# Gate balancing and token choice of a language-model tower split into two halves and moved into the neighbouring stages

### What is the reference?

```python
h = take(idx2vec, x)                                     # (32, 512, 128)
h = h + gated_delta_net(layernorm(h), ...)               # conv, silu, chunked scan, gate
y = layernorm(h)
# for each sequence: n = 512 tokens, e = 8 experts, m = n // e
def _sinkhorn(logits):
    t = log(clip(logits, 1e-6))
    for _ in range(8):
        t = t - logsumexp(t, axis=-2, keepdims=True)     # over the tokens
        t = t - logsumexp(t, axis=-1, keepdims=True)     # over the experts
    return exp(t)
gates = _sinkhorn(einsum('bhnd,hde->bhne', y, gate_weight))
vals, idx = top_k(swapaxes(gates, -1, -2), m)            # m = 64 tokens for each expert
outputs = einsum('ebhmi,ehio->ebhmo', y[idx], expert_w) * vals
# a token chosen by several experts keeps the last of them (scatter with set)
return h + routed_back
```

### What was edited?

The balancing and choice of the first half (sequences 0 to 15) stand in the tower's program from turn 22 on, as `solve_part`, one or a few steps in each turn; turns 20 to 37 are written out instead of looped. The second half stands between the expert products of sequences 0 to 15, one step behind a chunk. The expert stage is written out and turns over three pairs of banks there, then over four, and VectorE's four steps of one chunk are interleaved with those of the next. The two halves have other tiles. In the convolution the first tap is written to the tile that SiLU later overwrites in place. The second normalization's scaling is done by VectorE in one step per chunk, where ScalarE did it with a bias from VectorE. The places (now 64 for each slot) of nearly all steps of the tower are others.

```diff
-FINE = 16
+FINE = 64
+SOLVE = SEQS // 2 + STAGES - 1          # turn 22
+LATE = SOLVE // RING * RING             # turn 20
+PARTS = (2, 1)
+RUN = 3
...
             for u in range(2 * RING):
-                iteration(*stages(u // RING, u % RING))
-            with loop(engine, 2, SEQS // RING) as i:
+                iteration(None, *stages(u // RING, u % RING))
+            with loop(engine, 2, LATE // RING) as i:
                 for u in range(RING):
-                    iteration(*stages(i, u))
-            for t in range(SEQS, SEQS + STAGES - 1):
-                iteration(*stages(t // RING, t % RING))
+                    iteration(None, *stages(i, u))
+            for t in range(LATE, SEQS + STAGES - 1):
+                iteration(t - SOLVE if t >= SOLVE else None, *stages(t // RING, t % RING))
...
+        def sinkhorn_turn(k, a):
+            it = 2 * k - 3 + a
+            return it if 1 <= k <= 4 and it >= 0 else None
+        def slot_of(g):
+            return g % RUN if g < SEQS // 2 * NC else (3, 1, 2, 0)[g % NC]
...
 # SyncE
+                if k is not None and k >= STAGES + 5:
+                    q = k - STAGES - 5
+                    sp_.wait_ge(s["O_ready"], SEQS - RING + q + 1)
+                    load(q)
+                if k == 0:
+                    for i in range(2):
+                        sp_.wait_ge(lg_stored[i], 16 * (SEQS // 4))
+                    sp_.dma_start(K2[0], logit_d[0:D]).then_inc(k_in[0], 16)
...
 # TensorE
+            def row_sums(h, it):
+                if h and it == 0:
+                    pe.wait_ge(kt_ready[h], PARTS[h])
+                pe.wait_ge(sk[h], 5 + 4 * it + 2)
+                for c in range(NC):
+                    mm = pe.matmul(ROWS[h][:, c * HALF:c * HALF + HALF], K2[h][:, cols(c)], c16[:, h], start=True, stop=True)
+                mm.then_inc(rows_p[h], 1)
...
+            def solve_part(slot, k):
+                for a in range(2):
+                    it = sinkhorn_turn(k, a)
+                    if it is not None and slot == (2 + 4 * a) * FINE + 40:
+                        row_sums(0, it)
+                    if it is not None and slot == (4 + 4 * a) * FINE + 40:
+                        col_sums(0, it)
...
+            def solve_read(slot, k):
+                for a in range(2):
+                    it = sinkhorn_turn(k, a)
+                    if it is not None and slot == (3 + 4 * a) * FINE:
+                        pe.wait_ge(sk[0], 5 + 4 * it + 3)
+                    if it is not None and slot == (5 + 4 * a) * FINE:
+                        pe.wait_ge(sk[0], 5 + 4 * it + 4)
...
+            def solve_between(u):
+                n, c = divmod(u, NC)
+                if u == 4:
+                    pe.wait_ge(s["lg_ready"], SEQS)
+                    turn(1, 0)
+                if 5 <= u < 5 + 2 * (SINKHORN - 1):
+                    (col_sums if (u - 5) % 2 else row_sums)(1, (u - 5) // 2)
+                if u == 5 + 2 * (SINKHORN - 1):
+                    last_rows(1, 0)
+                if u == 55:
+                    higher(1, 0)
+                if u == 57:
+                    turn_back(1, 0)
+            for n in range(SEQS):
+                pe.wait_ge(batch_in[n % RING], 16 * (n // RING + 1))
                 for c in range(NC):
...
+                    u = n * NC + c
+                    if before(u) is not None:
+                        pe.wait_ge(acc_e[3], before(u) + 1)
+                        pe.wait_ge(part_ready, before(u) + 1)
+                    elif u >= RUN:
+                        pe.wait_ge(wt_ready[1], 1)
...
                     mm.then_inc(y_chunk, 1)
+                    solve_between(u)
...
 # ScalarE
-                    act.activation(kT[:, q], conv["k"][:, :], ACT.Silu).then_inc(silu["k"], 1)
+                    act.activation(kT[:, q], kT[:, q], ACT.Silu).then_inc(silu["k"], 1)
...
-                if slot == 145:
-                    act.wait_ge(s["ln2_bias"], n + 1)
-                    for c in range(NC):
-                        a = act.activation(x2[:, c], hall[:, bass.ds(n, 1), c].rearrange("p a d -> p (a d)"), ACT.Identity,
-                                           bias=nb2[:, c:c + 1], scale=rs2[:, c:c + 1])
-                    a.then_inc(s["x2_ready"], 1)
...
 # VectorE
+            def normalize(src, mv, rs, dst, n, rstd_, ready):
+                dve.wait_ge(rstd_, n + 1)
+                for c in range(NC):
+                    a = dve.tensor_scalar(dst[:, c, :], src[:, c], mv[:, c, 0:1], rs[:, c:c + 1],
+                                          ALU.subtract, ALU.mult)
+                a.then_inc(ready, 1)
...
-                if slot == 65:
-                    taps("k", 1, n, (1,))
-                if slot == 69:
-                    taps("k", 1, n, (2,))
-                if slot == 81:
-                    taps("k", 1, n, (3,))
+                if slot == 321:
+                    taps(kT[:, q], "k", 1, n, (1,))
+                if slot == 323:
+                    taps(kT[:, q], "k", 1, n, (2,))
+                if slot == 434:
+                    taps(kT[:, q], "k", 1, n, (3,))
...
+            def top_round(h, r):
+                src = work2[h] if r else K2[h]
+                after(h)
+                link(h, dve.max(top8[:, h], src))
+                after(h)
+                link(h, dve.match_replace(work2[h], top8[:, h], src, -1.0))
...
+            def solve_part(slot, k):
+                for a in range(2):
+                    it = sinkhorn_turn(k, a)
+                    if it is not None and slot == (2 + 4 * a) * FINE + 48:
+                        rows_back(0, it)
+                    if it is not None and slot == (4 + 4 * a) * FINE + 48:
+                        cols_back(0, it)
+                        col_scale(0, it + 1)
...
+                if 6 <= k < 10 and slot == 10 * FINE + 48:
+                    top_round(0, k - 6)
...
+            for u in range(SEQS * NC):
+                n, c = divmod(u, NC)
+                dve.wait_ge(y_chunk, u + 1)
+                if n >= 2 and c == 0:
+                    dve.wait_ge(out_ready, n - 1)
+                expert(u, 0)
+                if u:
+                    expert(u - 1, 2)
+                expert(u, 1)
+                solve_between(u)
+                if u:
+                    expert(u - 1, 3)
+                solve_after(u)
```

More of the change, by code:

```diff
@@ L223, in tower @@
         GATE = D + 2
+        ROWS = (PY[:, 2 * D:2 * D + NC * HALF], CO[:, 0:NC * HALF])
+        COLS = (PY[:, 2 * D:2 * D + HALF], PD[:, 0:HALF])
+        WIDE = (PY[:, 2 * D:4 * D], CO[:, :])
+        LAST = 5 + 4 * (SINKHORN - 1) + 2
+        GATES = [LAST + p + 1 for p in PARTS]
+        MASK = [g + 2 * (TOP // 8) + 1 for g in GATES]
         def chunks(ap):
@@ L353, in _, with store @@
             pipeline(sp_, iteration)
+            def store(n):
+                sp_.wait_ge(out_ready, n + 1)
+                sp_.dma_start(out_d[n:n + 1].rearrange("a (c p) d -> p (a c) d", p=CHUNK),
+                              ob[:, n % 2]).then_inc(out_stored[n % 2], 16)
+            for i in range(2):
+                sp_.wait_ge(lg_stored[i], 16 * (SEQS // 2))
+            sp_.dma_start(K2[1], logit_d[D:2 * D]).then_inc(k_in[1], 16)
             for i in range(2):
                 sp_.wait_ge(x2_stored[i], 16 * (SEQS // 2))
[L356 to L373, removed]
+            for n in range(SEQS):
+                if n + RING < SEQS:
                     sp_.wait_ge(y_chunk, n * NC + NC)
[L375 to L378, removed]
+                    load(n + RING)
+                store(n)
             for p in range(2):
@@ L489, in _ @@
             pipeline(pool, iteration)
-            def add(n, q, j):
-                p = q % 2
-                pool.wait_ge(part_ready, n * 2 + 2)
+            for n in range(SEQS):
+                p = n % 2
+                pool.wait_ge(part_ready, n * NC + NC)
                 pool.tensor_tensor(sums[:, 0], part[p][:, 0], part[p][:, 1], ALU.add)
@@ L681, in finish_part, with turn @@
                               ).then_inc(s["logit_p"], 1)
+            def turn(h, i):
+                if i == 0:
+                    pe.wait_ge(sk[h], 4)
+                else:
+                    pe.wait_ge(kt_ready[h], i)
+                per = NC // PARTS[h]
+                for c in range(per):
+                    mm = pe.transpose(WIDE[h][:, cols(c)], K2[h][:, cols(i * per + c)], ident)
+                mm.then_inc(kt_p[h], 1)
+            def row_sums(h, it):
[5 more added lines that the diff above has]
+                mm.then_inc(rows_p[h], 1)
@@ new lines, in col_sums, with last_rows @@
+            def col_sums(h, it):
+                pe.wait_ge(kt_ready[h], PARTS[h])
+                pe.wait_ge(sk[h], 5 + 4 * it + 3)
+                for c in range(NC):
+                    mm = pe.matmul(COLS[h], K2T[h][:, c], r_tok[:, h, c * HALF:c * HALF + HALF],
+                                   start=(c == 0), stop=(c == NC - 1))
```

(154 more changed lines are left out.)

410 lines of the change are left out of this document (180 added, 230 removed).

### What does the profiler show before the change?

How to read it: one execution, slowest core, us unless ns; L and a number is a source line. 1 busy time by engine, 2 the same in 40 slices (tenths; PEclk the granted TensorE clock), 3 DMA queues, 4 the chain that set the end, 5 groups by cost and what they waited for, 6 DMA issues and landing times.

```text
span 1235.9 us, 23490 instructions
## 1 busy us (share of the span) xinstructions
PE 1077.7 (87%) x6392; PEld 805.2 (65%) x6392; DVE 927.6 (75%) x3320; ACT 806.8 (65%) x2180; POOL 717.9 (58%) x837
## 2 busy tenths in 40 slices
PE   1689999999999999999999999998559469999996
PEld 0477877878777877877778777777349324444442
DVE  2578888888788887888888888775222777888886
ACT  1367788787887878878888778875410025666664
POOL 6466776667666776567766676442000017777776
PEclk9999999999999999999999999999855579999998
DMA  3010001000010001100011000000010002222221
GB/s 107 18 36 9 28 28 54 27 26 26 29 49 26 26 26 39 39 26 26 26 43 35 26 26 26 29 10 10 19 61 1 0 8 85 68 85 68 85 68 42
DMA packets 36090, 45.23 MB, mean 37 GB/s; under 512 B 4432, under 2 KB 20944, under 8 KB 36048
## 3 DMA queue, kind: packets, MB, share of 16 engines
q1 hardware_dynamic: 31952, 36.33, 8.8%
q0 software_dynamic: 4096, 8.40, 2.4%
HBM read 19.02 MB, written 17.30 MB: 29 GB/s over the span
## 4 chain that ended last, share of the span: by engine, by line
PE 36%; DVE 25%; issue 13%; POOL 12%; ACT 11%; DMA 1%; ACTq 0%; DVEq 0%; POOLq 0%; SPq 0%
PE bank L609 5%; ACT on L865 3%; POOL Vn L498 3%; POOL Vn L495 3%; PE bank L619 3%; POOL Vn L496 3%; DVE conv_v L960 3%; DVE on L1125 3%; PE bank L532 2%; PE bank L680 2%; DVE earg L1035 2%; POOL qg L504 2%; PE bank L750 2%; ACT x L873 2%; PE bank L716 2%
## 5 line engine op out<-in xcount | busy, mean ns | idle before, releaser
L750 PE MATMUL bank<-w,kT 128*128 128x512 f32 x512 | 221.4, 594 | 1.0 <-DVE wt L1241 1.0
L750 PEld LDWEIGHTS bank<-w,kT 128*128 128x128 f32 x512 | 95.3, 189 | 126.6 <-issue 103.8
L404 POOL DMA_INDIRECT h_in<-table_dram,idx x128 | 125.0, 977 | 57.5 <-issue 31.1
L919 ACT ACTIVATE Kd<-bank,gcur 128x128 f32<-128x128 f32 x256 | 68.5, 410 | 134.7 <-PE bank L750 94.5
L609 PE MATMUL bank<-T,Bo 128*128 128x128 f32 x768 | 131.4, 294 | 11.8 <-ACT T L836 11.8
L836 ACT ACTIVATE T<-bank 128x512 f32<-128x512 f32 x192 | 113.2, 590 | 40.9 <-PE bank L619 37.6
L437 POOL TENSOR_TENSOR qg<-qT,gam 128x512 f32<-128x512 f32 x32 | 40.6, 1270 | 162.4 <-ACT gam L822 162.4
L619 PE MATMUL bank<-Ym,Ro 128*128 128x128 f32 x768 | 124.2, 284 | 5.3 <-DVE Ym L1096 1.4
L609 PEld LDWEIGHTS bank<-T,Bo 128*128 128x128 f32 x768 | 100.9, 191 | 41.2 <-ACT T L836 39.5
L619 PEld LDWEIGHTS bank<-Ym,Ro 128*128 128x128 f32 x768 | 103.0, 191 | 31.9 <-issue 21.3
L1261 DVE SCALAR_TENSOR_TENSOR PT<-bank,gcur,PT 128x128 f32<-128x128 f32 x384 | 117.1, 347 | 6.7
(11 more groups left out here) (172 smaller groups left out, 2956.2 us busy)
## 6 DMA issues: line engine op xcount, KB each, us to landing
hall<-h_in SPq DMA_DIRECT2D x32, 256.0 KB, 2.3
x_dram<-x2T SPq DMA_DIRECT2D x32, 256.0 KB
kT<-x_dram SPq DMA_DIRECT2D x32, 256.0 KB, 2.6
out_dram<-qg SPq DMA_DIRECT2D x32, 256.0 KB, 2.4
h_in<-table_dram,idx POOLq DMA_INDIRECT x128, 2.5
w<-weights_dram SPq DMA_DIRECT2D x1, 844.5 KB, 4.5
cst<-consts_dram SPq DMA_DIRECT2D x1, 768.0 KB, 6.0
logit_dram<-lg SPq DMA_DIRECT2D x32, 16.0 KB
```

What stands on the lines that cost most here:

```text
L404: pool.indirect_dma_start(out=h_in[:, p, c, :], out_offset=None, in_=table_d, in_offset=bass.IndirectOffsetOnAxis(ap=idx[:, p, c:c + 1], a ...
L750: mm = pe.matmul(bank[2 * c + k][:, :], xb[:, q, c * D:c * D + D], w[:, W_EXP + PE_BANK * k:W_EXP + PE_BANK * (k + 1)], start=True, stop=True)
L919: a = act.activation(part[p][:, e, c], bank[2 * c + 1][:, e * D:e * D + D], ACT.Copy, scale=gcur[:, p, c, 4 + e:5 + e])
```

### What were the times without the change?

| | us |
|---|---|
| median of the runs | 1237.88 |
| profiled execution, its own time | 1238.12 |
| its span | 1235.9 |
| busy TensorE (PE) | 1077.7 (87%) |
| busy VectorE (DVE) | 927.6 (75%) |
| busy ScalarE (ACT) | 806.8 (65%) |
| busy GpSimd (POOL) | 717.9 (58%) |
| expert products, L750, busy | 221.4 |
| chain that ended last | PE 36%, DVE 25%, issue 13%, POOL 12%, ACT 11% |

### Faster or slower?

Run time went down by 3.8%.

The changed kernel takes 1191.38 us (median of 4 runs, 1190.39 to 1191.73) against 1237.66 us for the kernel before (four runs) on the same chips: a ratio of 0.9624, 95% interval 0.9607 to 0.964. That is 46.3 us less, where 68 were forecast; the time lies inside the forecast range.

A forecast was written before the change was run, and what follows sets the result against it. The prediction took the stretch between tower and experts, where TensorE and VectorE take turns, as removable from the path: 1237.9 - 98 + 18 + 21 - 9 = 1170 us, range 1143 to 1194.

The forecast's parts named there:

- The stretch between the stages: Between last gate values and first expert products: balancing and token choice stand alone; moving them removes about 98 us.
- The first half in the tower: Turns 22 to 35: of 13 us of products and 25 us of VectorE, 18 us exposed.
- The second half under the expert products: First 64 expert chunks: 13 us of TensorE products added whole, 8 us for held-back banks, in all 21.
- The new places and the normalization on VectorE: All 32 tower turns: 0.3 us gained on a turn of 25, 9 us in all.
- Slower, by turns that wait on every step of the balancing: Tower: TensorE stalls 6 us in each of 14 turns, places cost 1 us a turn; about 1277 us, slower 0.03.

### Why was the prediction near in its time and missed its largest cost?

The main cause of the measured 46.3 us is that the 100 us between the tower and the expert products, in which TensorE and VectorE took turns at half clock (granted 0.50, which is 1.2 GHz, for most of it), are gone: the first expert product came 100.2 us behind the last gate values before, and comes with them now. Of these 100 us, about 72 were given back inside the two neighbouring stages, 50 in the tower and 22 under the expert products; the tower's own new order brought 17.5 us on top: 1237.7 - 17.5 - 100 + 50 + 22 is 1192, and 1191.4 was measured. Forecast were 1170 us.

- *The stretch between the stages, 98 us off the path:* right. The time from the last gate values to the first expert product was 100.2 us, and 99.5 us in a kernel with the new tower and the old balancing.
- *The first half in the tower, 18 us of its 13 us of products and 25 us of VectorE exposed:* this is the step that failed. With the new tower the last gate values go off at 887.4 us without the move and at 937.4 us with it, 50 us later. The forecast took TensorE's and VectorE's busy shares of a turn, 94% and 85%, for room in which half of the work would vanish, and it counted no waits between the two. Taking things away one after the other showed three parts. With the reads of TensorE's sums taken from a constant tile, so that TensorE no longer waited for a read nor VectorE for a sum, the kernel took 1169.9 us, 21.5 us less: the sums share a bank with the steps of the tower's triangular inverse, so TensorE stood still in each round until VectorE had read them, and the inverse, which is on the chain of the turn, stood still with it. With the products left out as well it took 1164.7 us, another 5.2 us only. With VectorE's and ScalarE's steps left out too it took 1139.1 us, another 25.6 us: VectorE's steps were paid almost in full. A turn to which only one maximum and one replacement were added, 1.25 us of VectorE's busy time, became 1.34 us longer.
- The three parts make 52.3 us, and the two towers differ by 50. In the kernels of the three parts the late turns are written out, in the kernel with the old balancing they are looped. Without any step of the first half a turn takes 24.6 us in the one and 24.8 us in the other, and the last gate values go off at 883.2 and at 887.4 us; that the loop is the reason was not tested.
- The 21.5 us hold a second thing that the forecast did not have, the clock. In the turn that transposes the gate values and in the one with the two long reciprocals TensorE first stood still, for 1.4 and 2.8 us, and then ran for some 3 us at 0.50 of its clock. By its products there, 0.43 us for a pair that takes 0.22 us elsewhere, this cost an estimated 1.6 us in each; without the reads both turns ran at full clock.
- Which of the two waits counts was not separated: sums in a bank of their own were not tried, and VectorE's wait for the sums (3.1 us in the three turns with two rounds, beside 7.2 us of TensorE) would stay then.
- The three parts depend on the order in which they are taken away. The products are cheap once the waits are gone, because the turn then hangs on VectorE and TensorE has 2.2 us or more of idle time in it; in the changed kernel itself the chain that ended last shows them, 0.81 us for each group of sums, ahead of each wait. What the products would cost with the waits kept was not tried.
- On why the wait stands there at all: the sums lie in another part of the same bank, so no data is overwritten. The Trainium skill, on the page "PSUM — Partial Sum Buffer", section "PSUM bank collisions raise a hardware error", says that a write by TensorE and a read by VectorE in one bank and quadrant (32 partitions) at once raise an error, at disjoint columns too. No run here shows it: the wait was never removed while VectorE read the bank.
- *The second half under the expert products, 13 us of products and 8 us of waits for banks:* right in the sum of 21, and by chance, as both of its terms missed. Without the second half the kernel took 1169.6 us, 21.8 us less. By the trace it was 16.9 us of products, since transposes and the wide sums were not in the 13, and 3.8 us of waits for banks.
- *The new places and the normalization on VectorE, 9 us:* the direction was right, the size half of it. The new tower alone took 1219.6 us, 17.5 us less. A turn went from 25.5 to 24.8 us on the mean, 0.7 us instead of 0.3, with TensorE's busy time unchanged (24.0 to 24.2 us), ScalarE's 1.3 us lower and VectorE's 0.5 to 0.8 us higher. Which of its edits brings it, the places, the convolution in place or the normalization, was not separated.
- *Slower, by turns that wait on every step of the balancing:* the mechanism was there, but it cost 3.1 us in each of the three turns with two rounds, 4.2 us in the turn with the long reciprocals, 5.7 us in that with the transposes and about 2 us in the last two, where 6 was feared in all 14. The turns that hold only maxima and replacements read no sums, and four of these six kept their length without the reads.

Summed up: the first half was set 32 us too low and the second 1, the gain of the places 8.5 us and the stretch 2 us too low. These leave 22 us; forecast and measurement differ by 21. That the time lies near the forecast owes something to luck: the gain of the places, for which the forecast had no row, made up a quarter of the miss.

### What carries over to other kernels?

An engine's idle share in a pipelined stage is not room by itself. VectorE was busy 85 to 91% of a turn, yet its added steps were paid one to one, since they stood on the chain of the turn, behind and ahead of its other steps in program order. TensorE's products cost little only where the turn hung on VectorE: of 2.9 us added to such a turn 1.7 us went into TensorE's idle time. Before work is moved under a full stage, its time on the engine that sets that stage is to be counted whole, and each hand-over between engines, here a sum that has to be read out of a bank before the stage's own chain may write it, is to be counted again by itself. The move still paid, because the stretch that it emptied was one in which each engine waited for the other, at half clock.

### What did the runs show of the hardware?

A short stop of TensorE inside a full stage was followed twice by a fall of its clock. In the changed kernel it stood still for 1.4 us in the turn of the transposes, and then had 0.55 of its clock on the mean for 3.7 us, between stretches at full speed (length, busy us of TensorE, its weight loads, VectorE, ScalarE and GpSimd, then the clock and the DMA):

```profile
541.00:542.50 1.50, 0.11 (x2) 0.00 (x0) 1.22 (x4) 1.48 (x10) 0.01 (x1) 1.00 0.02 5
542.50:546.24 3.74, 3.71 (x19) 3.71 (x19) 0.78 (x2) 0.38 (x1) 2.23 (x2) 0.55 0.00 0
546.24:549.00 2.76, 1.91 (x12) 1.14 (x10) 1.99 (x12) 2.11 (x5) 0.00 (x0) 1.00 0.00 0
```

The other fall came behind a stop of 2.8 us, in the turn of the long reciprocals; a stop of 1.8 us later in that turn had none behind it. What decides was not tested.

VectorE's steps between SBUF tiles can stretch while GpSimd adds. The product of the gates with the mask (128 x 512, L1305) took 0.69 us for the first half in the tower and 1.64 us for the second in the expert stage, where it began inside one of GpSimd's additions; the timeline of the changed kernel (start us, duration us):

```profile
1052.96 1.35 POOL L518 TENSOR_TENSOR qg<-PT,Vn 128x512 f32<-128x512 f32 x1
1053.22 1.64 DVE L1305 TENSOR_TENSOR Bo<-Bo 128x512 f32<-128x512 f32 x1
```

In the same way the scaling of 16 columns (L1272), 0.235 us in the tower at the median, took 1.25 us three times out of seven in the expert stage. Each time it started 0.04 to 0.05 us behind an addition on GpSimd, and ended with it; three others, with no addition running, took 0.23 us:

```profile
979.09 1.26 POOL L513 TENSOR_TENSOR Vn<-Vn 128x512 f32<-128x512 f32 x1
979.14 1.25 DVE L1272 TENSOR_SCALAR c<-cst,col 128x16 f32<-128x16 f32 x1
```

The Trainium skill, on the page "SBUF — State Buffer", section "SBUF: two separate sides", says that VectorE and GpSimd share a pair of ports, that of a GpSimd operation and a VectorE operation in a two-port mode or with two SBUF inputs whichever starts first holds the pair for its whole instruction, and that the other is fully blocked. These rows agree with it; no run here took GpSimd's additions away to test it.
